# Key tiles stacked by TensorE with a 0/1 matrix at the hand-over from layer 0 to layer 1

### What is the reference?

```python
def reference(x, ...):                       # x: 2 x 1024 x 512
    xn = layernorm(x)
    x = x + attention0(xn) + ffn0(xn)        # per token: a 16 x 16 softmax over feature dims; routed LoRA
    xn = layernorm(x)
    return x + attention1(xn) + ffn1(xn)     # causal attention, 32 heads of 16; routed LoRA

def attention1(x, wq, wk, wv, wo):
    q, k, v = proj(wq), proj(wk), proj(wv)   # B, 32, T, 16
    q, k = rope(q), rope(k)
    scores = q @ k.T / sqrt(16)
    attn = softmax(where(causal, scores, -inf))
    return (attn @ v) @ wo
```

### What does the change do?

A 0/1 matrix `spread` is made by GpSimd in layer 0. With it TensorE puts the parts of a key tile onto the 96 rows of the stack in PSUM (12 matmuls a tile) and ScalarE copies them into `k_stk`: tiles 5 and 7 of group 0, tiles 6 and 7 of group 1. The shift rows of group 0 are turned by eight small transposes straight to their two partitions and copied by VectorE and ScalarE. The pieces of the second key half, for the second query tile of groups 0 and 1, are cut by key tile: two of two heads over tiles 4 and 5, one of four heads over tile 6, one over tile 7, each with the mask added by a matmul. The early part of the plan holds 19 entries where it held 16, the shift of group 0 among them, and 3 queue entries where it held 9 come before the first X. The rows of ones of slots 1 to 4 are copied from slot 0 by transfers, and SyncE's loads are issued in a new order. Some semaphores of VectorE in the routing code are merged, with the operations unchanged (not shown).

```diff
+def keys_of(n):
+
+    n -= SECOND
+    return (range(2 * n, 2 * n + 2), 0, 2 * P) if n < 2 else (range(HG), n * P, (n + 1) * P)
+
+
 def after(eng, sem, n):
...
 def attention_plan():
-    ahead = [("S", u, n) for u in range(3) for n in range(HG)] + [("S", 0, n) for n in range(HG, SECOND)]
+    ahead = [("S", u, n) for u in range(2) for n in range(HG)] + [("S", 0, n) for n in range(HG, len(PIECES) - 1)]
+    ahead += [("S", 1, HG), ("S", 0, len(PIECES) - 1), ("S", 1, HG + 1), ("SHIFT", 0)]
...
     queue = [("S", u, n) for u in range(GROUPS) for n in range(len(PIECES)) if ("S", u, n) not in ahead]
-    for u in range(GROUPS):
+    for u in range(1, GROUPS):
         at = queue.index(("S", u, len(PIECES) - 1)) + 1
-        queue.insert(min(at + (2 if u else 1), len(queue)), ("SHIFT", u))
+        queue.insert(min(at + 2, len(queue)), ("SHIFT", u))
     start, queue = queue[:START], queue[START:]
...
 DONE_C = CH - 1
-EARLY, START = 4 * HG, 9
+EARLY, START = HG + len(PIECES) + 3, 3
 PLAN = attention_plan()
...
             for n in range(len(JOBS)):
-                if n == len(JOBS) - 1:
-                    last_keys(sp, n, k7_in)
+                if n == JOBS.index((5, "k")):
+                    written(sp, JOBS.index((4, "k")))
+                    load_keys(sp, 0, HALF, 5 * P, second_in[0])
+                elif n == len(JOBS) - 1:
+                    written(sp, n - 2)
+                    load_keys(sp, 1, HALF, 6 * P, second_in[1])
                 write_parts(n)
...
                     sp.wait_ge(S["wq_done"], CH)
-                    for u in range(FIRST):
+                    for u in range(FIRST - 1):
                         if u == 1:
...
                         load_keys(sp, u, 0, HALF, first_in[u])
-            written(sp, *range(len(JOBS) - 3, len(JOBS)))
-            load_keys(sp, 1, HALF, SEQ, second_in[1])
+            load_queries(sp, FIRST - 1, 0, P, first_in[FIRST - 1])
+            load_keys(sp, FIRST - 1, 0, HALF, first_in[FIRST - 1])
+            written(sp, len(JOBS) - 2, len(JOBS) - 1)
+            load_keys(sp, 2, HALF, SEQ, second_in[2])
             for e in PLAN:
-                if e[0] == "SHIFT":
+                if e[0] == "SHIFT" and e[1]:
                     shift_rows(sp, e[1])
-                    if e[1] == 0:
-                        for u in range(2, FIRST):
-                            load_keys(sp, u, HALF, SEQ, second_in[u])
-                    elif e[1] + FIRST - 1 < GROUPS:
+                    if e[1] == 1:
+                        load_keys(sp, 3, HALF, SEQ, second_in[3])
+                    if e[1] + FIRST - 1 < GROUPS:
                         load_whole(e[1] + FIRST - 1)
...
-                rows = k_stk[n][KR:KR + 2, :, :].rearrange("p h s -> p (h s)").bitcast(F32)
+                rows = k_stk[0][KR:KR + 2, :, :].rearrange("p h s -> p (h s)").bitcast(F32)
                 g.memset(rows, ONES).then_inc(S["pads_r"], 1)
...
            g.memset(vpad[:, :, 0:HEADS * VW].rearrange("p t (h w) -> p t h w", w=VW)[:, :, :, HD:], 1.0).then_inc(S["ones_r"], 1)
+            g.memset(spread[:, :, :, :, :], 0.0).then_inc(S["memz"], 1)
+            pool.wait_ge(S["memz"], 4)
+
+            for k, blocks in enumerate(((2, 4, 5), (1, 3), (0,))):
+                for b in blocks:
+                    for half in range(2):
+                        rows = spread[half * GF:(half + 1) * GF, k, :, b, :]
+                        g.affine_select(out=rows, in_=rows, compare_op=ALU.not_equal, fill=1.0, base=0,
+                                        pattern=[[-1, HG], [-HG, HD]], channel_multiplier=1).then_inc(S["spread_r"], 1)
+            pool.wait_ge(S["spread_r"], 2 * NT)
             rstd_of(1, 1)
...
                 if t == 5:
-                    ones_row(0)
+                    ones_row()
...
             last_keys(g, k6, k6_in)
-            written(pool, k5)
-            load_keys(g, 0, HALF, JOBS[k6][0] * P, second_in[0])
+            pool.wait_ge(S["p2_full"], T)
             for n in range(1, NSTK):
-                ones_row(n)
+                g.dma_start(k_stk[n][KR:KR + 2, :, :], k_stk[0][KR:KR + 2, :, :]).then_inc(S["pads_in"], 16)
             for u in range(2, FIRST):
...
                 take_off(bank_of(n), negb, part[buffer_of(n)][:, :, place(n, k), :], ("hi_sub", "mid_sub")[k])
+
+            def spread_keys(m, k):
+
+                u, n, bank = SPREADS[m]
+                if m == 0:
+                    pe.wait_ge(S["roped_r"], len(JOBS) - 1)
+                elif m == 1:
+                    pe.wait_ge(S["stk_r"], 1)
+                rows = slice(u % 2 * GF, (u % 2 + 1) * GF)
+                pe.wait_ge(S[("hi_r", "mid_r", "low_r")[k]], n + 1)
+                if k == 0:
+                    pe.wait_ge(S["spread_r"], 2 * NT)
+                for h in range(HG):
+                    last = te.matmul(ps[0:KR, bank, h * P:(h + 1) * P], spread[rows, k, h].rearrange("p b d -> p (b d)"),
+                                     part[buffer_of(n)][rows, 0, place(n, k), :], start=(k == 0 and h == 0),
+                                     stop=(k == NPARTS - 1 and h == HG - 1), skip_group_check=True)
+                if k == NPARTS - 1:
+                    last.then_inc(S["stk_full"], 1)
...
                     if u == 0:
-                        pe.wait_ge(k6_in, 16 * NT)
-                        pe.wait_ge(k7_in, 16 * NT)
+                        pe.wait_ge(S["stk_r"], 1)
+                elif u == 0 and n == SECOND + 2:
+                    pe.wait_ge(k6_in, 16 * NT)
+                elif u == 1 and n == SECOND + 2:
+                    pe.wait_ge(S["stk_r"], 3)
+                elif u < TURNED and n == SECOND + 3:
+                    pe.wait_ge(S["stk_r"], (2, 4)[u])
                 bank = s_free(("S", u, n))
+                if u < TURNED and n >= SECOND:
+                    heads, k0, k1 = keys_of(n)
+                    for j, h in enumerate(heads):
+                        te.matmul(bank[:, j * (k1 - k0):(j + 1) * (k1 - k0)], q_stk[u][0:KR, h, P:QS],
+                                  k_stk[u][0:KR, h, HALF + k0:HALF + k1], start=(j == 0), stop=False, skip_group_check=True)
+                    te.matmul(bank.rearrange("p (j k) -> p j k", j=len(heads)), identb[:, :],
+                              stair[:, k0:k1].unsqueeze(1).broadcast_to([P, len(heads), k1 - k0]), start=False, stop=True,
+                              skip_group_check=True).then_inc(S["s_full"], 1)
+                    return
                 te.matmul(bank, q_stk[u % NSTK][0:KR, h, qt * P:(qt + 1) * P],
...
                 bank = s_free(("SHIFT", u))
+                if u == 0:
+                    pe.wait_ge(S["low_r"], len(JOBS))
+                    for j in range(HG * NQT):
+                        half, at = divmod(j, HG)
+                        last = te.matmul((bank, ps[:, S_RING, :])[half].bitcast(BF16)[KR:KR + 2, at * P:(at + 1) * P], nshift[:, :, j // NQT, j % NQT],
+                                         identb[:, :], start=(at == 0), stop=(at == HG - 1), is_transpose=True, tile_position=(0, KR))
+                    last.then_inc(S["s_full"], 1)
+                    return
                 te.transpose(bank.bitcast(BF16)[0:2 * HG * NQT, 0:P], nshift[:, :, :, :].rearrange("p n h k -> p (n h k)"),
...
                 if kb == 0:
-                    shift_landed(pe, u)
-                    if u < NSTK:
-                        pe.wait_ge(S["pads_r"], u + 1)
+                    if u:
+                        shift_landed(pe, u)
+                    else:
+                        pe.wait_ge(S["s_read"], S_AT[("SHIFT", 0)] + 1)
+                        pe.wait_ge(S["rows_r"], 1)
+                    if u == 0:
+                        pe.wait_ge(S["pads_r"], 1)
+                    elif u == 1:
+                        pe.wait_ge(S["pads_in"], 16 * (NSTK - 1))
                 after(pe, S["x_read"], n - X_RING + 1)
...
             piece()
-            project_k(T - 1, {1: lambda: sub2(T - 1), 3: lambda: turn_job(k6), 4: piece, 7: lambda: sub_job(k6, 0), 8: piece,
+            project_k(T - 1, {1: lambda: sub2(T - 1), 2: piece, 3: lambda: turn_job(k6), 5: piece, 7: lambda: sub_job(k6, 0), 8: piece,
                               11: piece})
-            project_v(T - 1, {1: lambda: sub_job(k6, 1), 3: piece, 6: piece, 8: piece, 9: lambda: turn_job(k7)})
+            def spread_all(m):
+                for k in range(NPARTS):
+                    spread_keys(m, k)
+
+            project_v(T - 1, {1: lambda: sub_job(k6, 1), 2: piece, 3: lambda: spread_all(0), 5: piece, 7: lambda: turn_job(k7), 9: piece})
             piece()
             sub_job(k7, 0)
-            early_pieces(2)
+            spread_keys(1, 0)
+            piece()
             sub_job(k7, 1)
+            spread_keys(1, 1)
+            piece()
+            spread_keys(1, 2)
             early_pieces(3)
+            spread_all(2)
+            piece()
+            spread_all(3)
+            shifts(0)
...
+
```

(101 more changed lines are left out.)

### What does the profiler show before the change?

How to read it: one execution, slowest core, us unless ns; L and a number is a source line. 1 busy time by engine, 2 the same in 40 slices (tenths; PEclk the granted TensorE clock), 3 DMA queues, 4 the chain that set the end, 5 groups by cost and what they waited for, 6 DMA issues and landing times.

```text
span 261.1 us, 4775 instructions; the slowest of 8 cores (257.8 to 261.1 us)
## 1 busy us (share of the span) xinstructions
PE 226.0 (87%) x1633; PEld 152.3 (58%) x1633; DVE 200.1 (77%) x492; ACT 128.8 (49%) x240; POOL 123.5 (47%) x125
## 2 busy tenths in 40 slices
PE   4588688699989999999889994679999999999974
PEld 1365455577757878778566751146566566566542
DVE  1585699899999998968989786847898899983101
ACT  2484873743745455360535623034764665876220
POOL 3009691796487879989240589700100101045000
PEclk9999999999999999999999999559999999999997
DMA  6988019600112202023048465662666255000002
GB/s 158 265 203 299 1 27 273 172 16 0 34 29 62 60 0 63 0 58 61 29 89 179 95 126 67 135 136 45 147 119 140 56 115 159 8 0 3 0 3 80
DMA packets 31112, 22.91 MB, mean 88 GB/s; under 512 B 22158, under 2 KB 25518, under 8 KB 30704
## 3 DMA queue, kind: packets, MB, share of 16 engines
q1 hardware_dynamic: 30400, 21.92, 35.1%
q0 software_dynamic: 688, 0.69, 2.1%
HBM read 17.91 MB, written 4.46 MB: 86 GB/s over the span
## 4 chain that ended last, share of the span: by engine, by line
PE 57%; DVE 19%; issue 6%; DMA 5%; POOL 5%; ACT 3%; SPq 3%; DVEq 0%; POOLq 0%; ACTq 0%
PE ps L576 22%; PE ps L794 7%; PE ps L746 7%; PE ps L774 6%; PE ps L582 3%; DMA raw<-in_w0r 3%; POOL prod_qk L490 3%; DVE ps L1198 2%; PE ps L588 2%; PE ps L834 2%; DVE masked L1415 2%; DVE ps L1180 2%; SPq L353 1%; DMA q_stk<-shift_t 1%; PE ps L684 1%
## 5 line engine op out<-in xcount | busy, mean ns | idle before, releaser
L1102 ACT ACTIVATE probs<-ps 128x1024 f32<-128x1024 f32 (+3 forms) x64 | 43.8, 707 | 44.2 <-PE ps L774 29.6
L1415 DVE CUSTOM_DVE_ANT_0 masked<-ps,stair 128x512 bf16<-128x512 f32 x64 | 41.6, 687 | 9.6 <-PE ps L746 9.1
L554 POOL TENSOR_SCALAR_AFFINE_SELECT probs<-probs 128x512 f32<-128x512 f32 x16 | 10.1, 634 | 63.8 <-ACT probs L1102 63.8
L490 POOL TENSOR_TENSOR prod_qk<-qkv 128x1024 f32<-128x1024 f32 x16 | 37.9, 2376 | 4.3 <-DVE ps L1198 3.2
L501 POOL TENSOR_TENSOR prod_av<-pe,qkv 128x1024 f32<-128x1024 f32 x15 | 35.7, 2393 | 6.8 <-ACT pe L986 6.8
L746 PE MATMUL ps<-k_stk,q_stk 96*128 96x512 bf16 x96 | 34.9, 416 | 4.3 <-DMA k_stk<-part 3.4
L774 PE MATMUL ps<-q_stk,k_stk 98*128 98x256 bf16 (+5 forms) x256 | 31.7, 239 | 2.7 <-DMA q_stk<-shift_t 2.7
L774 PEld LDWEIGHTS ps<-q_stk,k_stk 98*128 98x128 bf16 x256 | 20.6, 100 | 15.1 <-DMA q_stk<-shift_t 3.5
L461 POOL TENSOR_TENSOR rstd<-vare,neg_half 128x1 f32<-128x1 f32 x16 | 8.8, 550 | 41.6 <-DVE vare L1144 38.4
L794 PE MATMUL ps<-probs,vpad 128*32 128x256 f32 (+5 forms) x512 | 23.9, 305 | 0.0
L961 ACT CAST part<-ps 128x512 bf16<-128x512 f32 x30 | 17.5, 584 | 12.2 <-PE ps L588 6.0
(11 more groups left out here) (178 smaller groups left out, 515.3 us busy)
## 6 DMA issues: line engine op xcount, KB each, us to landing
kparts<-part SPq DMA_DIRECT2D x16, 192.0 KB, 3.4
xs<-in_x SPq DMA_DIRECT2D x8, 256.0 KB, 6.3
k_stk<-kparts SPq DMA_DIRECT2D x4, 384.0 KB, 5.1
k_stk<-kparts SPq DMA_DIRECT2D x11, 128.0 KB, 4.3
k_stk<-kparts SPq DMA_DIRECT2D x7, 192.0 KB, 4.3
raws<-in_wq SPq DMA_DIRECT2D x4, 256.0 KB, 4.9
raws<-in_wff SPq DMA_DIRECT2D x4, 256.0 KB, 7.9
raws<-in_wk SPq DMA_DIRECT2D x1, 1024.0 KB, 8.6
```

Of the source, the lines that this page charges most:

```text
L490: g.tensor_tensor(prod_qk[:, d:d + h], q[:, d:d + h].unsqueeze(2).broadcast_to([P, h, HD, HKV]), k.unsqueeze(1).broadcast_to([P, h, HD, HK ...
L1102: sc.activation(probs[:, n % P_RING, :, q0:QS], src, ACT.Exp, scale=SM_SCALE).then_inc(S["x_read"], 1)
L1415: v.tensor_tensor_reduce(masked[:, k % 2, :], src, stair[:, :], 1.0, -3.0e38, ALU.add, ALU.max, col).then_inc(S["s_read"], 1)
```

### What were the times without the change?

| | before |
|---|---|
| median of three runs | 264.64 us |
| the profiled execution, device time | 262.86 us |
| its span, slowest core | 261.1 us (cores 257.8 to 261.1) |
| TensorE busy | 226.0 us (87%) |
| VectorE busy | 200.1 us (77%) |
| ScalarE busy | 128.8 us (49%) |
| GpSimd busy | 123.5 us (47%) |
| chain that ended last | TensorE 57%, VectorE 19%, DMA 5%, GpSimd 5% |

### What did the forecast say?

The prediction took two transfers between dependent steps to bound the kernel before the first X, and TensorE after it. Its sum was 264.6 - 6 - 2 + 1.5 = 258.1 us; it predicted 258.0 us, range 254.8 to 261.8 us.

### What happened to the run time?

The kernel now needs 3.0% less time.

The changed kernel took 256.59 us (median of four runs, 255.95 to 257.71), the kernel before 264.53 us beside it. The ratio is 0.970, with a 95% interval of 0.966 to 0.974, so it is 7.9 us faster.

What follows compares the result with a forecast made beforehand.

Steps and rivals of the forecast that it cites:

- Faster, by 6 to 7 us: Whole kernel: 264.6 us before, 258.0 us predicted; chance 0.88 of being faster by over 0.3%.
- The case for a slower kernel: Spread matmuls delay projections, the clock falls anyway, VectorE limits attention, later loads stall it: 266 us; chance of slower 0.07.
- The first score block near 165.4 us: Start of attention: the first X starts 6 us earlier, near 165.4 us, with both transfers replaced by engine work.
- The way from the last cast to the first block: Last key tile's cast, about 0.5 us after 159.4 us, through stack, shift operations and transposes to first X near 165.4 us.
- The clock gives back up to 2.5 us: Behind the first X: some 5 us of X work at half clock give back up to 2.5 us if the clock stays up.
- 1.5 us of work left for later: After the first X: fewer pieces done ahead and more matmuls in cut pieces cost TensorE about 1.5 us.
- The two later terms: After the first X: 2 us gained from the clock and 1.5 us lost to later work.
- the first term: Ahead of attention: 6 us gained by the earlier first X.

### Why was the prediction right, and where its terms were off?

**The main cause.** The gain comes from taking two transfers out of the chain that leads to the first exponentials of attention, together with the half clock that each wait brings on. With both brought back, and all else of the change kept, the kernel took 267.83 us, against 256.59 us for the changed kernel and 264.53 us before. With only the shift rows by a transfer again it took 264.16 us, with only the last key tile by transfers again 264.45 us. The rest of the change (the earlier plan, the cut pieces, the rows of ones, the loads) therefore brings nothing by itself and costs some 3 us while those waits stand. The transfer of the shift rows costs so much only where it waits behind other loads and TensorE stands idle for it: still a transfer, but issued ahead of the loads, and with the wait filled by eight matmuls without use, it left the kernel at 257.64 us. How much of that is the earlier issue and how much the filling wasn't timed; in the profiles the way to the first score block is 2.6 us shorter than with the late transfer, and the stretch behind it 1.5 us.

**Faster, by 6 to 7 us.** The forecast was 258.0 us with a range of 254.8 to 261.8 us; 256.59 us lies in it. The reading behind it held: the stretch from 160 to 171 us was bound by transfers between dependent steps, and what followed was TensorE's, so that an earlier start reached the end. In the mean of the profiled cores the first score block of attention came 3.9 us earlier, and the end 5.5 us. The case for a slower kernel, with VectorE as the new limit of attention, did not come: from 190 to 220 us VectorE is busy for 27.61 us and TensorE for 29.57 of 30, where it was 27.11 and 29.28.

**The first score block near 165.4 us: oversized.** It was worked out as 6 us earlier on the slowest core of the kernel before (171.45 us there). That core's first block came at 167.0 us, 4.4 us earlier, and the mean of the cores at 166.7 us, 3.9 us earlier. The way from the last cast to the first block was sized well as a whole, 5.4 us measured on the slowest core against 5.5 us forecast, but not in its steps: 1.2 us to the tile in the stack (1.3 forecast), 2.5 us on to the end of the shift operations (1.7 forecast), 1.7 us from there to the score block (2.5 forecast). What was missed lies ahead of that last cast of the last key tile (ScalarE's), which was reckoned 0.5 us later than before and came 2.4 us later in the mean (161.3 us, 158.9 before). Some 0.8 us were there before any spread matmul ran, at the last cast of tile 5's keys (148.6 us, 147.8 before). The kernel with the early shift transfer, the same up to there, had it at 147.9 us, and the kernel before with its waits filled, as yet unchanged there, at 149.1: this part varies from one execution to the next. The added work behind that cast took some 0.7 us. The other 0.8 us or so come from a wait that is new. The pieces of the second query tile are made earlier than before, and on four cores the last queries had not landed: TensorE waited 0.6 to 1.8 us for them, 1.5 us on the slowest core. On core 3 the clock fell after that wait (0.59 and 0.55 of full from 156 to 160 us), and its first block came last of all, at 168.6 us. The load of a key tile that now stands right behind the write of those queries has a part in it. With it elsewhere, GpSimd could start on the queries 4.3 to 4.4 us after the write on every core, in place of up to 5.9 us, and the wait on core 3 was 0.6 us. That kernel took 266.21 us all the same, since the load then held up TensorE by 3.5 us or more at the next step.

**The clock gives back up to 2.5 us: right.** The sum used 2 us. With the waits of the kernel before filled by matmuls without use, three cores kept the full clock (1.00) from the first block to the end and took 86.5 us for that stretch. In the kernel before the two cores with the shortest spell of half clock behind the first block, 3.5 us, took 88.0 us: 1.5 us more. The spell is 4.8 us in the mean of its cores, which makes some 2.1 us, an estimate from these two. The time of the slowest core fell by only 0.3% with the filling: its first block came 1.8 us later in the mean, and on three cores the clock still fell. The Trainium skill says in "TensorE: Matmul & The Clock Gate" (section "What's actually happening") that half clock is the default and activity lifts it. With that rule the trace agrees: the clock falls to 0.50 in the waits of the kernel before, and is 1.00 there once they are filled. What the forecast left out is that a fall ahead of the first block slows the work that still leads to it. With the last key tile by transfers again, twelve spread matmuls took 1.51 us instead of 0.87, and the first block came 5.7 us later for a wait of 3.6 us (means of the cores).

**1.5 us of work left for later: oversized.** At full clock from the first block to the end the changed kernel needs 87.1 us (five cores) and the old plan 86.5 us (three cores): 0.6 us. The two later terms together were forecast as 0.5 us of gain, and were 1.7 us in the mean of all cores. Too much gain in the first term (6 us for 3.9) and too much cost in this one (1.5 us for 0.6) cancel in part. By the profiles the gain is 5.5 us where the sum gave 6.5, by the medians 7.9, so that the number came out this near is in part luck.

**What stays open.** The profiles account for 5.2 us of the slowest core's time, the medians for 7.9. The profiled execution of the kernel before was 1.7 us quicker than its median and that of the changed kernel 1.1 us slower; which waits vary so is seen only in part, as for the queries above. The rows of ones by transfers and the other new places of loads weren't tried alone.

### What carries over to other kernels?

Price a wait of TensorE on a critical chain at more than its own length. Three kernels here had a wait of 3.6 to 4.2 us (means of their cores) put back or moved onto the chain. Their cores took 5.4 to 8.6 us longer in the mean, and the slowest core 7.6 to 9.6 us: by the delay, by half clock on the work still ahead of the goal, and by half clock after it. The earlier the wait stood on the chain, the more it cost here, as more work runs slowly behind it.

Where a transfer only rearranges a few kilobytes between two steps, a matmul with a 0/1 matrix and one copy can take its place (1.2 us against 3.6 us here). Taking out one of two such waits gives only a part: 3.4 to 3.7 us here, and 11.2 us for both. Where the transfer stays on the chain, try first to issue it ahead of the bulk loads of its queue and to give TensorE work meanwhile; with both, the kernel here was 1.0 us slower than the changed one (1.7 us by the kernels before beside them). And when pieces are moved up, the landing of each of their operands has to be read from the trace, not only the one that the change is about.

### What did the runs show of the hardware?

- A wait can be far shorter than the slow stretch behind it. On core 3 of the changed kernel TensorE waited 1.8 us (to 154.8 us) and then worked without a break, yet its clock was 0.59 and 0.55 of full from 156 to 160 us and 1.00 only after that. On core 2, a wait of 1.5 us in the same place left the clock at 1.00. Windows of core 3 (us, then busy us and instructions of TensorE's matmuls, its weight loads, VectorE, ScalarE and GpSimd, then the clock):

```profile
154.00:156.00 2.00, 1.23 (x14) 0.89 (x14) 1.60 (x3) 0.00 (x0) 2.00 (x5) 1.00 0.47 108
156.00:158.00 2.00, 2.00 (x9) 1.22 (x7) 0.37 (x1) 0.58 (x1) 2.00 (x5) 0.59 0.71 146
158.00:160.00 2.00, 2.00 (x10) 1.35 (x8) 0.32 (x1) 0.59 (x1) 2.00 (x5) 0.55 0.44 78
160.00:162.00 2.00, 2.00 (x14) 1.07 (x12) 1.38 (x2) 0.54 (x1) 0.47 (x1) 1.00 0.75 140
```

- Some 25 matmuls without use kept the clock at 1.00 up to the first block on all cores of the kernel before, in waits where it had fallen to 0.50. A last wait of 0.8 to 1.4 us behind them left it at 1.00, on four cores, and one of 1.6 to 2.7 us was followed by a fall to half, on three. Eight such matmuls (1.7 us) filled the last wait of the kernel with the early shift transfer, with the clock at 1.00; what it would have been with that wait left empty no run shows.
- The 4 KB transfer of the shift rows took at most 2.3 us from its issue to the first block when it was issued ahead of the loads of its queue, and 3.6 us on the slowest core of the kernel before. The Trainium skill gives a fixed cost of about 2.0 us for a transfer issued from GpSimd ("DMA: Bandwidth & Descriptors", section "Anatomy of one DMA — SWDGE (gpsimd) path"). This one was issued by SyncE, and its 2.3 us or less lie near that.
